# A new table of MLP layers in the batches of the edge stage

**Profile.** One profiled execution on the slowest core, in us unless ns is written; L12 is line 12 of the kernel. 1 busy time (PEld: TensorE's weight loads), 2 busy tenths in 40 slices (PEclk: granted clock), 3 DMA queues, 4 the chain that ended last, 5 costly groups with the idle time before them and its releaser, 6 DMA issues.

```text
span 633.5 us, 11346 instructions
## 1 busy us (share of the span) xinstructions
PE 591.2 (93%) x3335; PEld 345.1 (54%) x3335; DVE 374.8 (59%) x1040; ACT 351.5 (55%) x498; POOL 229.6 (36%) x303
## 2 busy tenths in 40 slices
PE   5679999979998999999999899999999998999996
PEld 2455555544554555555469543333334433888885
DVE  6745455343574656646356788888888887322221
ACT  5145656522212221232223479999999986777772
POOL 4345555600000000000042656666666664695000
PEclk7699999998999999999999899999999999999999
DMA  8999999999999999999112145656575663011112
GB/s 302 380 396 398 400 409 409 370 366 375 350 356 371 383 374 363 373 375 364 45 46 53 27 88 111 116 110 117 110 117 111 114 118 66 26 74 74 74 74 81
DMA packets 131499, 140.46 MB, mean 222 GB/s; under 512 B 83995, under 2 KB 86001, under 8 KB 131461
## 3 DMA queue, kind: packets, MB, share of 16 engines
q1 hardware_dynamic: 130645, 139.72, 67.7%
q10 hardware_dynamic: 816, 0.26, 0.2%
HBM read 114.29 MB, written 6.40 MB: 191 GB/s over the span
## 4 chain that ended last, share of the span: by engine, by line
PE 76%; DMA 18%; DVE 2%; SPq 1%; issue 1%; ACT 0%; POOL 0%; DVEq 0%
DMA ring_mem<-edge_attr_in 15%; PE ps L1623 13%; PE ps L1558 13%; PE ps L1534 13%; PE ps L1283 11%; PE ps L1319 7%; PE ps L1404 7%; PE ps L1325 6%; DMA x_sb<-x_in 3%; PE ps L1314 2%; PE ps L1396 1%; SPq L421 1%; DVE ring_mem L1158 0%; DVE ring_mem L1156 0%; PE ps L1610 0%
## 5 line engine op out<-in xcount | busy, mean ns | idle before, releaser
L1029 DVE TENSOR_TENSOR big<-big,ps 128x64 f32 x319 | 70.6, 221 | 101.7 <-PE ps L1314 58.2
L1283 PE MATMUL ps<-ring_mem,side 128*32 128x256 f32 (+1 forms) x1596 | 104.3, 399 | 24.7 <-DMA ring_mem<-edge_attr_in 22.4
L1558 PE MATMUL ps<-side,ring_mem 128*128 128x512 f32 x196 | 95.3, 610 | 3.5 <-ACT ring_mem L789 3.5
L1283 PEld LDWEIGHTS ps<-ring_mem,side 128*32 128x32 f32 (+1 forms) x1596 | 51.7, 113 | 61.6 <-issue 31.9
L1623 PE MATMUL ps<-side,ring_mem 128*128 128x256 f32 x360 | 77.9, 379 | 0.0
L1623 PEld LDWEIGHTS ps<-side,ring_mem 128*128 128x128 f32 x360 | 68.4, 190 | 9.3
L734 ACT ACTIVATE side<-ps 128x512 f32<-128x512 f32 (+1 forms) x50 | 25.6, 512 | 85.2 <-PE ps L1283 84.9
L671 POOL TENSOR_TENSOR ring_mem<-ring_mem 128x512 f32<-128x512 f32 x48 | 61.3, 1276 | 30.0 <-DVE ring_mem L1170 30.0
L869 ACT ACTIVATE ring_mem<-big 128x1024 uint16 (+1 forms) x45 | 60.6, 1356 | 15.7 <-PE ps L1623 15.7
L631 POOL MEMSET ring_mem<- 128x128 f32 x1 | 0.2, 205 | 179.5 <-PE ps L1283 179.5
L1558 PEld LDWEIGHTS ps<-side,ring_mem 128*128 128x128 f32 x196 | 34.3, 192 | 56.1 <-issue 29.0
(11 more groups left out here) (141 smaller groups left out, 832.3 us busy)
## 6 DMA issues: line engine op xcount, KB each, us to landing
ring_mem<-edge_attr_in SPq DMA_DIRECT2D x84, 1024.0 KB, 8.3
ring_mem<-edge_attr_in SPq DMA_DIRECT2D x62, 256.0 KB, 4.9
x_sb<-x_in SPq DMA_DIRECT2D x16, 384.0 KB, 5.8
result<-x_sb SPq DMA_DIRECT2D x16, 384.0 KB
ring_mem<-ring_mem SPq DMA_TRANSPOSE x49, 2.4
big<-side SPq DMA_TRANSPOSE x49, 3.1
side<-L_gnn_W_in SPq DMA_DIRECT2D x2, 256.0 KB, 6.5
ring_mem<-L_ffn_W_x_in SPq DMA_DIRECT2D x2, 256.0 KB, 3.7
```

Of the source, the lines that this page charges most:

```text
L1029: dve.tensor_tensor(win, win, found[:, :, q * WINDOW:(q + 1) * WINDOW], ALU.add).then_inc(groups_added, 1)
L1283: return mm(ps[q * WINDOW:(q + 1) * WINDOW, SUM_BANKS[h], col:col + F], lhsT=hot[0:parts, h * 2 + j, t, :], rhs=ring8[0:parts, h * 2 + j, ...
L1558: last = mm(ps[:, s % 2, :], lhsT=xn_t[:, s % 2, k, :], rhs=wc[:, k, :], start=(k == 0), stop=(k == KF - 1))
```

**Starting point.**

| what | value |
|---|---|
| time, median of 3 runs (lowest to highest) | 634.09 us (633.94 to 634.98) |
| span of the profiled execution | 633.5 us |
| TensorE matmul busy | 591.2 us (93%) |
| VectorE, ScalarE, GpSimd busy | 374.8, 351.5, 229.6 us |
| third-layer matmuls, L1404 | 196, 46.0 us busy |
| first-layer edge matmuls, L1319; second-layer, L1325 | 104, 46.7 us; 104, 45.2 us |

**Reference program.**

```python
def gnn(vertex, edge_features, receivers, W1, b1, W2, b2, W3, b3):
    aggr = segment_sum(edge_features, receivers, num_vertex)      # 100000 edges x 256, sorted by receiver
    h = relu(concat([vertex, aggr], -1) @ W1 + b1)                # 6250 nodes, 512 -> 256
    h = relu(h @ W2 + b2)
    return h @ W3 + b3

x = x + gnn(layernorm(x), edge_attr_256, dst, W1, b1, W2, b2, W3, b3)
x = x + ffn(layernorm(x))   # softmax over 64 slices in 8 heads, slice tokens, attention between them, projection
```

**Patch.** The tables that give each batch its layer are drawn up anew. The first layer of tile 0 stands in batch 20 instead of 21 and waits there for the sums of all of the first 40 chunks; batch 29, which had no layer, gets one; every batch from 20 to 49 now has exactly one. Nine of the ten second layers stand one batch behind the first layer of their tile (the other two behind), and nine triples instead of seven are in the edge stage. So after that stage two triples fewer are left, in TensorE's, VectorE's and GpSimd's order, and the single last tile now comes between the last two triples.

```diff
@@ -48,9 +48,9 @@
 TRIPS = 25
 
 
-L1_AT = {21: 0, 22: 1, 26: 2, 30: 3, 33: 4, 36: 5, 39: 6, 41: 7, 44: 8, 46: 9, 49: 10}
-L2_AT = {23: 0, 24: 1, 28: 2, 32: 3, 35: 4, 38: 5, 42: 6, 43: 7, 47: 8, 48: 9}
-L3_AT = {25: 0, 27: 1, 31: 2, 34: 3, 37: 4, 40: 5, 45: 6}
+L1_AT = {20: 0, 22: 1, 26: 2, 30: 3, 33: 4, 36: 5, 39: 6, 41: 7, 44: 8, 46: 9, 49: 10}
+L2_AT = {21: 0, 24: 1, 27: 2, 31: 3, 34: 4, 37: 5, 40: 6, 42: 7, 45: 8, 47: 9}
+L3_AT = {23: 0, 25: 1, 28: 2, 29: 3, 32: 4, 35: 5, 38: 6, 43: 7, 48: 8}
 L1_TILES = len(L1_AT)
 L2_TILES = len(L2_AT)
 L3_TRIPLES = len(L3_AT)
@@ -149,6 +149,7 @@
     MLP_CHUNKS = (TILES - 1) // 4
     L1_NODES = L1_TILES * 4 * P
     assert CHUNKS == UNROLL * TRIPS and TAIL_GROUPS == 3 and (E - E_TAIL) % ROWS_PER_PART == 0
+    assert L3_TRIPLES + 5 == TRIPLES - 2
     assert TILES == TRIPLES * X_TILES + 1 and TRIPLES == 2 * (X_TRIPS - 2) and L1_TILES == MLP_CHUNKS - 1
 
     with ExitStack() as ctx:
@@ -647,10 +648,9 @@
             rstd(0, 0, FIRST, FIRST)
             pool.wait_ge(fold_t, 1)
             pool.memset(wqkv, 0.0).then_inc(late_clear, 1)
-            for i in range(L3_TRIPLES + 1, TRIPLES - 2):
+            for i in range(L3_TRIPLES + 1, TRIPLES - 1):
                 rstd(i - L3_TRIPLES, i * X_TILES, X_TILES, i * X_TILES + X_TILES)
-            rstd(RSTD_STEPS - 3, TILES - 1, 1, TILES - 2 * X_TILES)
-            rstd(RSTD_STEPS - 2, (TRIPLES - 2) * X_TILES, X_TILES, TILES - X_TILES)
+            rstd(RSTD_STEPS - 2, TILES - 1, 1, TILES - X_TILES)
 
 
             pool.memset(sw_sum, 0.0).then_inc(sw_summed, 1)
@@ -1141,8 +1141,6 @@
             dve.wait_ge(fold_v, fold_step(dve.tensor_tensor(heads(c_bc), heads(ps[:, 2, :]),
                                                             bsl_bc.unsqueeze(1).broadcast_to([P, H, G]), ALU.add)))
             fold_step(dve.tensor_tensor(heads(c_bc), heads(c_bc), inv_all, ALU.mult))
-            full_residual(L3_TRIPLES + 5, 4)
-            full_residual(L3_TRIPLES + 6, 6)
 
 
             def soft_step(t, s, i):
@@ -1169,10 +1167,9 @@
                     else:
                         dve.tensor_tensor(out, out, by, ALU.mult).then_inc(sw_ready, 1)
 
-            residual(TRIPLES - 2, TRIPLES, 1, 3)
-            residual_stats(TRIPLES - 2, TRIPLES, 1, TILES - 2 * X_TILES)
-            residual(TRIPLES - 1, TRIPLES - 2, X_TILES, 4)
-            residual_stats(TRIPLES - 1, TRIPLES - 2, X_TILES, TILES - X_TILES)
+            full_residual(TRIPLES - 2, 4)
+            residual(TRIPLES - 1, TRIPLES, 1, 3)
+            residual_stats(TRIPLES - 1, TRIPLES, 1, TILES - X_TILES)
             residual(TRIPLES, TRIPLES - 1, X_TILES, 6)
             residual_stats(TRIPLES, TRIPLES - 1, X_TILES, TILES)
             dve.wait_ge(fold_v, 7)
@@ -1357,7 +1354,7 @@
                 if isinstance(b, int) and b in L1_AT:
 
                     pe.wait_ge(w1b_in, 16)
-                    pe.wait_ge(groups_added, sums_ahead(b * 2 - 2, groups) + CREDIT)
+                    pe.wait_ge(groups_added, sums_ahead(max(TWOS, b * 2 - 2), groups) + CREDIT)
                     banks_free(b)
                     for m in range(KF):
                         first_layer_edges(L1_AT[b], m, bank_of(b)).then_inc(h1e_psum, 1)
@@ -1485,6 +1482,7 @@
 
             i = L3_TRIPLES
             pe.wait_ge(h2_ready, 2 * L2_TILES + H2_CREDIT)
+            pe.wait_ge(x2_ready, i)
             full_layer3(i, 4)
             layer2(MLP_CHUNKS - 2, 4 * P, [ps[:, m, :] for m in range(KF)])
             pe.wait_ge(groups_added, CREDIT + ALL_SUMS)
@@ -1509,13 +1507,9 @@
             layer2(MLP_CHUNKS, P, [ps[:, 0, m * P:(m + 1) * P] for m in range(KF)])
             fold_biases()
             pe.wait_ge(x2_ready, i + 4)
-            full_layer3(i + 5, 4)
-            pe.wait_ge(x2_ready, i + 5)
-            full_layer3(i + 6, 6)
+            full_layer3(TRIPLES - 2, 4)
             pe.wait_ge(h2_ready, 2 * (MLP_CHUNKS + 1) + H2_CREDIT)
             third_layer(TRIPLES, 1, 3).then_inc(l3_psum, 1)
-            pe.wait_ge(x2_ready, i + 6)
-            full_layer3(TRIPLES - 2, 4)
 
 
             def norms(of, first):
@@ -1562,7 +1556,7 @@
                     token_sums(1)
 
 
-            pe.wait_ge(x2_ready, i + 8)
+            pe.wait_ge(x2_ready, i + 5)
             full_layer3(TRIPLES - 1, 6)
             pe.wait_ge(fold_v, 7)
             run_steps(pe, soft_step, TILES + 3, 1, (TILES - 1) // NORM_SLOTS - 1, NORM_SLOTS)
```

**Predicted.** Edge data bound the kernel up to batch 20, then nearly all TensorE. Two triples gone save 5.2 us, half a microsecond is lost behind the stage and as much won in it: about 5.3 us, to 628.8 us, range 626.8 to 631.0.

**Outcome.** Run time went down by 0.58%.

The changed kernel took 629.86 us in the median of six runs (629.38 to 632.99), the kernel before 634.15 us in six runs: 4.29 us less, a ratio of 0.9942 (95% interval 0.9924 to 0.9960). On another chip, where both kernels spread more, it was 631.30 against 633.69 us, a ratio of 0.9965 (0.9936 to 0.9995).

The account below looks back on a forecast made before the run.

Parts of the forecast that it names:

- The term forecast for it, 5.2 us: Behind the edge stage: two triples leave a stretch TensorE alone sets, 2.6 us each, 5.2 us together.
- the edge stage ends where it ended: Edge stage: batches 30 to 49 hold five triples and fifteen other layers in both tables; same end within a microsecond or two.
- TensorE come to batch 30 when its data land anyway: Edge stage: after the refilled batches TensorE reaches batch 30 near the time its data land anyway, about 196.8 us.
- filling batches 20 and 29 costs little: Edge stage: batch 20's layer falls into the wait for batch 21's data; batch 29, where TensorE waited 1.48 us, gains 2.85 us.
- a slow first layer in batch 21 (5.18 us) is replaced by a later, warmer one (3.63 us): Edge stage, batches 20 and 21: the layer in batch 20 replaces the 5.18 us first layer by one of 3.63 us.
- 2.30 us between a first layer and its second suffice: Edge stage: VectorE's sums and the ReLU fit; otherwise nine pairs 0.8 us late lose 7.2 us, giving 636 us (slower: 0.03).
- half a microsecond lost behind the stage: Behind the edge stage: half a microsecond counted as lost where VectorE follows with its residual sums.
- as much won in it: Edge stage: half a microsecond counted as won, against the same amount lost behind the stage.

**Why the prediction was right, and where it fell short.**

- **The main cause.** The time fell by 4.29 us (634.15 to 629.86 us) because two third-layer triples left a stretch that TensorE alone sets, while the edge stage that took them in ended almost where it had ended. The stretch from the first triple behind the edge stage to TensorE's restart in the softmax stage took 46.68 us before and 41.50 us after, 5.18 us less. With these two triples alone put back it was 46.68 us again, and the kernel took 633.12 us, on a chip on which the changed kernel took 631.30 us. The term forecast for it, 5.2 us from twelve matmuls per triple at the rate of the profile, held.
- **That the edge stage ends where it ended.** The number held: the first triple behind it starts 0.31 us later. The way there was another one. The forecast had TensorE come to batch 30 when its data land anyway, at 196.8 us, with the same work as before from there on. It began batch 30 at 193.20 us without a wait, and lost this lead to late second layers; that the two cancelled was luck. The stage is a balance of two shifts. With the filled batches but without the two triples it ended 2.6 us earlier than before (311.53 against 314.16 us, on two chips); the two triples cost 3.06 us there, of 5.70 us of matmuls. The rest ran in time that had been idle: a batch without a layer waits 0.72 us for the copy of its sums, so that a triple made it 1.92 us longer and not 2.85 us; and a wait for data went that had made one batch 0.75 us longer.
- **That filling batches 20 and 29 costs little.** The cost was small, and the wait of 1.48 us for the data of batch 30 went. But one reason given for it was wrong: that a slow first layer in batch 21 (5.18 us) is replaced by a later, warmer one (3.63 us). The new layer comes earlier (138.75 instead of 145.01 us), and the slow one was a matter of one execution: the granted clock was 0.50 there, and in a second profile of the kernel before it was 1.00 and the layer took 3.70 us. With the code of the changed kernel moved, the layer of batch 20 itself took 5.40 us. So the lead of 2.9 us at the first layer of batch 30 is that of one pair of profiles; in the second profiles of the two kernels, on two chips, it was 1.05 us (196.43 against 197.48).
- **That 2.30 us between a first layer and its second suffice.** This step failed. Three of nine pairs were late, by 1.27, 0.79 and 0.94 us, and the lead was spent. The forecast had counted turn and window sums against VectorE's sums and the ReLU, as if VectorE were free; it stood behind the statistics of the triple just ahead, after two triples in a row or in an even batch, where it had just loaded registers; three pairs behind a single triple in an odd batch were not late (the part of the registers was not tested by itself). With these moved one batch back no layer was late, the stage ended 1.01 us earlier, and the median fell from 631.30 to 627.94 us on the same chip, more than the profiles explain. The stage did not end earlier by the whole 1.86 us of that chip, as waits for data took 1.25 us of it; with half the data of twelve batches left out these went and the stage ended another 2.22 us earlier. So TensorE and the edge data set its end together.
- **The size.** Forecast were 5.3 us, though the terms (5.2, less half a microsecond lost behind the stage, plus as much won in it) add up to 5.2; measured 4.29 us. On another chip the two medians lay only 2.39 us apart (633.69 and 631.30), so that the forecast came so near is in part luck. In the two profiled executions the sum is 5.18 - 0.31 - 0.97 us. The half microsecond counted as lost behind the stage is not to be seen, as 5.18 of the 5.2 us arrived there. The half counted as won in the edge stage went to the late layers, and 0.31 us more was lost. The 0.97 us was not foreseen: 0.82 us of it is TensorE's wait for one transposing transfer of the softmax stage that took 4.48 us instead of 3.1 us, in nearly the same place in both profiles of the changed kernel. With the code of three engines 32 instructions further on, it came 10 us earlier in the stage, together with a load of code; in the kernel before, the load fell at 466 us, where the transfer beside it cost ScalarE 0.31 us and TensorE nothing. In all eight profiles a transfer beside such a load in the softmax stage took 4.1 to 4.9 us, where the median was 2.4 or 3.1 us. So the delay goes with the place of the code load and not with the work; by which path a load delays the transfer stays open.
- The Trainium skill, in "DMA: Bandwidth & Descriptors", section "Queues, rings and completion order", says that a DMA engine with work on several queue rows takes turns between them, packet by packet. The trace agrees in so far as the late transfer (4.48 us) had one packet of another queue, the load of code, beside it; the taking of turns itself no run here shows.

**What to carry to other kernels.**

Work moved from a stretch that one engine sets into one that two share is paid there in part: count the idle time it can fill (here a triple of 2.85 us cost 1.92 us in a batch without any layer, and a wait for data went), and price it at the rest. When a follower moves closer to its leader, add up the queue of the engine between them, with what it does for others just ahead, and put work nobody waits for, such as the statistics here, behind the handover. Below one per cent, the place of the code and the clock of a single execution weigh as well (here 0.47 to 1.21 us of TensorE's time for a transfer beside a code load, and 1.55 us for one slow layer): compare more than one profile before a late transfer is put down to the change, or a slow layer to the kernel.

**What was not expected of the hardware.**

An engine can stop in the middle of a block: with the code moved, TensorE paused for 1.70 us (316.90 to 318.60) between the sixth and the seventh matmul of a triple, with nothing to wait for in the program. One packet of a load of code fell into the pause, shortly after 317.1 us, and nothing else in the DMA queues; that the load was what TensorE waited for is inferred from this and not shown. The DMA view of that run from 316 to 318 us, which has a second such packet ahead of the pause:

```profile
q14 instruction: 2, 0.02, 2.4%
```

The other thing is the clock after one and the same pause. At the restart of the softmax stage TensorE had been idle for 2.88 us in each of the eight profiles at hand. In six the granted clock then fell for some microseconds, in the profile of the changed kernel to 0.50, the lower of its two levels (1.2 GHz); in the two of the second chip it stayed at 1.00 (2.4 GHz). Stretches of the changed kernel, and then of the kernel before on the second chip (busy time of the engines, the granted clock, DMA share, GB/s):

```profile
355.00:358.00 3.00, 2.44 (x3) 1.17 (x4) 2.17 (x3) 2.74 (x5) 2.29 (x4) 0.50 0.22 44
358.00:361.00 3.00, 3.00 (x5) 1.17 (x4) 1.59 (x3) 2.20 (x4) 0.72 (x2) 0.50 0.21 44
```

```profile
361.00:364.00 3.00, 3.00 (x8) 1.19 (x8) 2.59 (x4) 2.97 (x5) 2.24 (x2) 1.00 0.23 46
364.00:367.00 3.00, 3.00 (x8) 1.25 (x7) 2.40 (x5) 2.97 (x6) 2.02 (x2) 1.00 0.23 45
```

The first four matmuls took 3.78 us in the one and 1.98 us in the other, with the same work and the same pause. The part from the restart to the end took 272.7 to 274.0 us where the clock fell, and 270.4 and 271.0 us where it did not. The Trainium skill, in "TensorE: Matmul & The Clock Gate", Part 1, says that the number of slow matmuls at the start of one kernel varies from run to run; here the profiles differ in the same way in the middle of a kernel. As both profiles without a fall come from one chip, they do not show whether the chip or the single execution decides. The chip is not all of it: there, too, the clock fell behind other waits, to 0.63 in the first layer of batch 30 of the kernel before. Between the two profiles of the kernel before, the part from the restart to the end differs by 2.7 us (273.07 and 270.36 us), and by so much a single profile of a kernel with such a pause may mislead.
